# A transformer block on eight cores: the feed-forward in quarters, its gate in the second weights, residuals added by TensorE

### What is the reference?

```python
m = silu(mod) @ w_ada + b_ada               # shift, scale and gate, three times
h = _ln(x) * (1 + sc_msa) + sh_msa
x = x + _self_attn(h, w_qkv, b_qkv, w_so, b_so) * g_msa            # S
h = _ln(x) * (1 + sc_mca) + sh_mca
x = x + _topk_cross_attn(h, context, ...) * g_mca                  # X
h = _ln(x) * (1 + sc_mlp) + sh_mlp
u = h @ w_m1 + b_m1                                                # M: 256 -> 2048
a, b = u[..., :HID], u[..., HID:]                                  # HID = 1024
x = x + (silu(a) * b @ w_m2 + b_m2) * g_mlp                        # 1024 -> 256
# second layer, L: both inputs normalized and modulated, then attention
q = (_ada_ln(x, cond, Wss_q) @ Wq + bq); kv = (_ada_ln(ctx, cond, Wss_kv) @ Wkv + bkv)
x = x + (attention(q, kv) @ Wp + bp)
```

### What does the change do?

- The feed-forward goes in four quarters of 256 hidden columns, where it went in two halves. The tanh side and the halved linear side now both come from a; b stays in its PSUM bank and is the last factor.
- The gate of M is multiplied into w_m2 by POOL, 4 products (128x512) for each batch, and the part "gated" is gone.
- Four residuals (S of batch 0, X of both, M of batch 1) are added by PE: a product of the identity with x opens the sum in the bank, the output product goes onto it, statistics and normalization read the bank, and ACT copies it back to x afterwards (xcopy).
- The load list is split: gate M moves up, and the stores and loads of the gates stand ahead of m1a, m1b, m2, mods L, q L and out L.
- The planned times, and with them order and banks, are new on all engines; idle products are 512 wide where they were 128, and there are fewer of them. Some copies and sums move between ACT and DVE. The buffer "scores" is gone.

The diff, cut to its core (of the table DUE some lines that bear on this):

```diff
+QUARTERS = 4
+QB = HB // QUARTERS
...
-SP_LOADS = ("cond", "x", "cols", "mods S 1", "qk S", "v S", "ctx", "rows S", "gate biases", "gate S", "out S", "kv X",
-            "mods X", "q X", "rows", "gate X", "out X", "mods C", "kv L", "mods M", "m1a", "m1b", "gate M", "m2",
-            "mods L", "q L", "out L")
-LOADS = tuple(w for w in SP_LOADS if w not in ("cond", "cols", "rows S", "rows", "gate biases", "x", "ctx"))
+EARLY_LOADS = ("cond", "x", "cols", "mods S 1", "qk S", "v S", "ctx", "rows S", "gate biases", "gate S", "out S", "kv X",
+               "mods X", "q X", "rows", "gate X", "gate M", "out X", "mods C", "kv L", "mods M")
+LATE_LOADS = ("m1a", "m1b", "m2", "mods L", "q L", "out L")
+LOADS = tuple(w for w in EARLY_LOADS + LATE_LOADS
+              if w not in ("cond", "cols", "rows S", "rows", "gate biases", "x", "ctx"))
...
-    "idle 5": (7962, 96587,),
-    "idle 2": (43214, 46173, 56253, 99088,),
-    "idle 14": (51902,),
...
+    "idle 1": (6181, 42773,),
...
+    "res S": (22496,),
...
+    "xcopy S": (28370,),
...
+    "gate X": (35274,),
...
+    "gate_out X": (37712,),
...
+    "gate M": (39400,),
...
+    "gate_out M": (40659,),
...
+    "wgate X": (45227, 60659,),
...
+    "mods L": (49584,),
...
+    "wgate M 0": (50792, 73253,),
...
+    "mods_turn L": (51875,),
...
+    "pre X": (52180, 54254,),
...
+    "wgate M 3": (52866, 76675,),
+    "res X": (53048, 55040,),
+    "onorm X 0": (53208, 68947,),
...
+    "out X": (53553, 69546,),
+    "stats M": (54688, 70610,),
...
+    "wgate M 1": (55959, 68718,),
...
+    "xcopy X": (58124, 75283,),
+    "upa 3": (58304, 74589,),
...
+    "upb 3": (65591, 81263,),
...
+    "wgate M 2": (67483, 77910,),
...
+    "down 0": (68682, 83487,),
...
+    "down 3": (72644, 86079,),
+    "add M": (73708,),
+    "stats L": (74168, 87143,),
...
+    "res M": (None, 83055,),
...
+    "xcopy M": (None, 90046,),
...
+RES = [(k, n) for k in GATE for n in range(B) if planned(f"res {k}", n)]
+
+
+def new_x_bank(k, n):
+
+    return BANK[f"res {k}" if (k, n) in RES else "down 0" if k == "M" else f"out {k}", n][0]
...
+    **{("down 0" if k == "M" else f"out {k}", n): f"add {k}" for k in (*GATE, "L") for n in range(B) if (k, n) not in RES},
+    **{(f"res {k}", n): f"xcopy {k}" for k, n in RES},
...
-        w_gated = {k: sb(f"w_gated_{k}", P, B, CK, C) for k in "SX"}
+        w_gated = {**{k: sb(f"w_gated_{k}", P, B, CK, C) for k in "SX"}, "M": sb("w_gated_M", P, B, HB, C)}
...
-        scores = sb("scores", P, B, H, P)
...
         top_probs = x_norm["X"][:].rearrange("p b (h t) -> p b h t", t=TOPK)
-        sig_a = scores[:, :, 0:HB]
-        lin_b = scores[:, :, HB:2 * HB]
+        sig_a = probs[:, :, 0:HB]
+        half_a = probs[:, :, HB:2 * HB]
         glu = left[:, :, 0:HB]
...
+        def new_x_done(engine, k, n):
+
+            if (k, n) not in RES:
+                engine.wait_ge(x_done, nth(f"add {k}", n))
+            elif k == "M":
+                engine.wait_ge(down_done, nth(f"down {QUARTERS - 1}", n))
+            else:
+                engine.wait_ge(out_done, nth(f"out {k}", n))
+
+        def x_before(ln, n):
+
+            k = dict(X="S", M="X", L="M").get(ln)
+            if ln == "C":
+                return ctx_in[:, n]
+            return bank[new_x_bank(k, n)][:, 0:C] if (k, n) in RES else x[:, n]
...
-            for name in SP_LOADS:
+            for name in EARLY_LOADS:
                 dst, src, loaded = loads[name]
                 sp.dma_start(dst, src).then_inc(loaded, 16)
-            for i, k in enumerate("XM"):
+            for i, k in sorted(enumerate("XM"), key=lambda ik: nth(f"gate_out {ik[1]}", 0)):
                 sp.wait_ge(gate_ready, nth(f"gate_out {k}", 0))
                 for c in range(CK):
                     sp.dma_start(gates_dram[i, :, P * c:P * c + P],
                                  gate_rows[k][32 * c:32 * c + B]).then_inc(gates_stored[k], 16)
+            for i, k in enumerate("XM"):
                 sp.wait_ge(gates_stored[k], 16 * CK)
                 sp.dma_start(gates[:, GATE[k]], gates_dram[i].partition_broadcast(P)).then_inc(gates_loaded[k], 16)
+
+            for name in LATE_LOADS:
+                dst, src, loaded = loads[name]
+                sp.dma_start(dst, src).then_inc(loaded, 16)
             for n in Y_ORDER:
                 sp.wait_ge(x_done, nth("add L", n))
                 if name == "wgate":
...
+                    if k == "M":
+                        i = int(of[1])
+                        pool.wait_ge(w_loaded["m2"], 16)
+                        gate_loaded(pool, k)
+                        two = slice(QB * i, QB * i + QB)
+                        nc.gpsimd.tensor_tensor(w_gated["M"][:, n, two], w_m2[:, two],
+                                                gates[:, GATE[k], n].unsqueeze(1).broadcast_to([P, QB, C]),
+                                                ALU.mult).then_inc(w_gated_ready, 1)
+                        continue
...
+                    last = dict(X="S", M="X", L="M").get(k)
+                    if (last, n) in RES:
+                        pool.wait_ge(x_copied, nth(f"xcopy {last}", n))
+                    else:
+                        pool.wait_ge(norm_done, nth(f"norm {k}", n))
                     if k == "L":
...
+                if name == "xcopy":
+
+                    k = of[0]
+                    act.wait_ge(norm_done, nth(f"norm {dict(S='X', X='M', M='L')[k]}", n))
+                    nc.scalar.copy(x[:, n], bank[new_x_bank(k, n)][:, 0:C]).then_inc(x_copied, 1)
...
+                    to, function = (sig_a, ACT.Tanh) if name == "tanh" else (half_a, ACT.Identity)
+                    for j in range(QB):
+                        at = QB * i + j
+                        e = nc.scalar.activation(to[:, n, at], d[:, P * j:P * j + P], function, scale=0.5,
+                                                 bias=half_m1[:, at:at + 1])
+                    e.then_inc(tanh_done if name == "tanh" else half_a_done, 1)
...
-                        dve.wait_ge(x_done, nth(f"add {dict(X='S', M='X', L='M')[ln]}", n))
-                    nc.vector.bn_stats(ln_stats[:, m, n, 0:6], (ctx_in if ln == "C" else x)[:, n]).then_inc(bn_done, 1)
+                        new_x_done(dve, dict(X="S", M="X", L="M")[ln], n)
+                    nc.vector.bn_stats(ln_stats[:, m, n, 0:6], x_before(ln, n)).then_inc(bn_done, 1)
...
                     if k == "M":
-                        dve.wait_ge(gated_done, nth("gated", n))
-                        new = gated_m[:, n]
+                        dve.wait_ge(down_done, nth(f"down {QUARTERS - 1}", n))
                     else:
                         dve.wait_ge(out_done, nth(f"out {k}", n))
-                        new = bank[BANK[f"out {k}", n][0]][:, 0:C]
-                    nc.vector.tensor_tensor(x[:, n], new, x[:, n], ALU.add).then_inc(x_done, 1)
-                if name == "gated":
-                    gate_loaded(dve, "M")
-                    dve.wait_ge(down_done, nth("down 1", n))
-                    nc.vector.tensor_tensor(gated_m[:, n], bank[BANK["down 0", n][0]][:, 0:C], gates[:, GATE["M"], n],
-                                            ALU.mult).then_inc(gated_done, 1)
+                    nc.vector.tensor_tensor(x[:, n], bank[new_x_bank(k, n)][:, 0:C], x[:, n],
+                                            ALU.add).then_inc(x_done, 1)
                 if name == "swish":
                     i = int(of[0])
-                    s = sig_a[:, n, 4 * i:4 * i + 4].rearrange("p j t -> p (j t)")
+                    two = slice(QB * i, QB * i + QB)
+                    s = sig_a[:, n, two].rearrange("p j t -> p (j t)")
                     dve.wait_ge(tanh_done, nth(f"tanh {i}", n))
-                    dve.wait_ge(half_b_done, nth(f"half_b {i}", n))
+                    dve.wait_ge(half_a_done, nth(f"half_a {i}", n))
                     nc.vector.scalar_tensor_tensor(out=s, in0=s, scalar=1.0,
-                                                   in1=lin_b[:, n, 4 * i:4 * i + 4].rearrange("p j t -> p (j t)"),
+                                                   in1=half_a[:, n, two].rearrange("p j t -> p (j t)"),
                                                    op0=ALU.add, op1=ALU.mult).then_inc(swish_done, 1)
                 if name == "glu":
                     i = int(of[0])
-                    d = bank[BANK[f"upa {i}", n][0]]
+                    d = bank[BANK[f"upb {i}", n][0]]
                     dve.wait_ge(swish_done, nth(f"swish {i}", n))
-                    for j in range(4 * i, 4 * i + 4):
+                    dve.wait_ge(upb_done, nth(f"upb {i}", n))
+                    for j in range(QB):
+                        at = QB * i + j
                         e = nc.vector.scalar_tensor_tensor(
-                            out=glu[:, n, j], in0=d[:, P * (j % 4):P * (j % 4) + P],
-                            scalar=bias_cols[:, M1_COL + j:M1_COL + j + 1], in1=sig_a[:, n, j],
```

(204 more changed lines are left out.)

396 lines of the change are left out of this document (110 added, 286 removed).

### What did one profiled run look like?

How to read it: one execution, slowest core, us unless ns; L and a number is a source line. 1 busy time by engine, 2 the same in 40 slices (tenths; PEclk the granted TensorE clock), 3 DMA queues, 4 the chain that set the end, 5 groups by cost and what they waited for, 6 DMA issues and landing times.

```text
span 114.5 us, 2872 instructions; the slowest of 8 cores (112.3 to 114.5 us)
## 1 busy us (share of the span) xinstructions
PE 99.9 (87%) x928; PEld 82.6 (72%) x928; DVE 81.8 (71%) x340; ACT 74.9 (65%) x258; POOL 35.5 (31%) x70
## 2 busy tenths in 40 slices
PE   6999999949999989788895998879699879699990
PEld 6999788638896669465594997558499758477750
DVE  0361798656667999998989999997516296619931
ACT  4007669994992999976235998820247849956950
POOL 5040304960201018429998332211420001400010
PEclk9999999999999999999999999999999999999999
DMA  1999999999999945002000000000000000000101
GB/s 52 209 233 334 307 281 236 257 267 321 321 311 383 319 165 64 27 3 91 10 0 0 9 0 3 0 0 0 6 0 0 0 0 0 0 6 0 45 3 46
DMA packets 5086, 12.33 MB, mean 108 GB/s; under 512 B 776, under 2 KB 1360, under 8 KB 4944
## 3 DMA queue, kind: packets, MB, share of 16 engines
q1 hardware_dynamic: 4928, 11.89, 35.8%
q10 hardware_dynamic: 144, 0.26, 0.6%
HBM read 11.89 MB, written 0.27 MB: 106 GB/s over the span
## 4 chain that ended last, share of the span: by engine, by line
PE 54%; DVE 17%; ACT 13%; issue 8%; POOL 6%; DVEq 0%; POOLq 0%; ACTq 0%
PE bank L1245 8%; ACT probs L822 7%; PE bank L1150 7%; PE bank L1366 6%; PE bank L1321 5%; PE bank L1237 4%; PE bank L1341 4%; PE bank L1260 4%; PE bank L1357 4%; DVE left L1058 3%; PE bank L1375 3%; DVE left L1048 3%; DVE top L1053 3%; PE bank L1214 2%; DVE probs L1064 2%
## 5 line engine op out<-in xcount | busy, mean ns | idle before, releaser
L822 ACT ACTIVATE probs<-bank,minus_max 128x128 f32<-128x128 f32 x76 | 24.6, 385 | 5.7 <-DVE minus_max L1009 3.5
L1366 PE MATMUL bank<-h_t_S,w_m 128*128 128x128 f32 x128 | 15.3, 276 | 1.7 <-ACT h_t_S L763 1.7
L1366 PEld LDWEIGHTS bank<-h_t_S,w_m 128*128 128x128 f32 x128 | 14.7, 192 | 2.0 <-issue 2.0
L1321 PE MATMUL bank<-ident,probs 128*128 128x128 f32 x96 | 14.3, 278 | 2.1 <-DVE probs L1064 1.3
L844 ACT COPY probs_t<-bank 128x512 f32<-128x512 f32 x24 | 13.7, 623 | 3.7 <-PE bank L1321 3.5
L1321 PEld LDWEIGHTS bank<-ident,probs 128*128 128x128 f32 x96 | 10.6, 141 | 4.8 <-issue 2.7
L763 ACT ACTIVATE h_t_S<-bank,mod_all 128x128 f32<-128x128 f32 x16 | 6.4, 458 | 10.6 <-PE bank L1214 5.6
L725 POOL COPY inv_t<-inv 128x128 f32<-128x128 f32 x12 | 3.9, 328 | 27.0 <-DVE inv L1091 27.0
L669 POOL TENSOR_TENSOR ln_rstd<-ln_mv,minus_half 128x1 f32<-128x1 f32 x10 | 5.6, 559 | 20.4 <-DVE ln_mv L964 20.3
L1150 PE MATMUL bank<-ident 128*128 128x128 f32 x76 | 10.0, 278 | 0.8 <-ACT probs L822 0.7
L1009 DVE TENSOR_REDUCE minus_max<-bank 128x4 f32<-128x512 f32 x16 | 10.2, 682 | 0.4 <-PE bank L1260 0.3
(11 more groups left out here) (131 smaller groups left out, 208.3 us busy)
## 6 DMA issues: line engine op xcount, KB each, us to landing
w_m<-in_w_m1a SPq DMA_DIRECT2D x1, 1024.0 KB, 20.2
w_m<-in_w_m1b SPq DMA_DIRECT2D x1, 1024.0 KB, 22.3
w_m<-in_w_m SPq DMA_DIRECT2D x1, 1024.0 KB, 21.8
bias_rows<-in_bias_rows SPq DMA_DIRECT2D x1, 640.0 KB, 13.2
w_qkv<-in_w_qk_S SPq DMA_DIRECT2D x1, 512.0 KB, 6.4
w_kv_X<-in_w_kv_X SPq DMA_DIRECT2D x1, 512.0 KB, 9.5
w_mods_X<-in_w_mods_X SPq DMA_DIRECT2D x1, 512.0 KB, 10.4
w_mods_C<-in_w_mods_C SPq DMA_DIRECT2D x1, 512.0 KB, 15.7
```

The costliest lines, as they stand in the source:

```text
L822: e = nc.scalar.activation(probs[:, n, i], src[i], ACT.Exp, bias=minus_max[:, n, i:i + 1], accum_out=None if k == "X" else sums[:, n, at:a ...
L1321: e = nc.tensor.transpose(d[:, P * j:P * j + P], probs[:, n, SLOTS * g + j], ident[:])
L1366: e = nc.tensor.matmul(d[:, P * j:P * j + P], w_m1[:, c, at:at + P], h_t["M"][:, n, c], start=(c == 0), stop=(c == CK - 1))
```

### How fast was the old version?

| | us |
|---|---|
| time, median of 3 runs (116.08 to 116.95) | 116.38 |
| span of the profiled execution, slowest core (all cores 112.3 to 114.5) | 114.5 |
| busy PE / DVE / ACT / POOL in the span | 99.9 / 81.8 / 74.9 / 35.5 |
| busy PE / DVE from 30 to 46 us | 15.4 / 13.6 of 16 |
| busy PE / DVE from 46 to 78 us | 27.0 / 31.2 of 32 |
| busy PE / DVE from 78 to 92 us | 12.5 / 6.3 of 14 |
| busy PE / DVE from 92 to 115 us | 17.6 / 13.6 of 23 |
| chain of work that ended last, by engine | PE 54%, DVE 17%, ACT 13%, issue 8%, POOL 6% |

### What was predicted before the run?

Taking DVE (full 46 to 78 us), then a PE, ACT and DVE chain of batch 1 as bounds, it took 3.4 us of gains off 116.4 and added 1.2 us for POOL and late loads: 114.2 us, range 111.4 to 117.6.

### Did it help?

The edit cost 11.6% of the run time.

The changed kernel takes 130.18 us (median of 4 runs, 130.01 to 130.36), the kernel before beside it 116.66 us: ratio 1.116, 95% interval 1.110 to 1.122. It is 13.5 us slower, far outside the forecast range.

The account below looks back on a forecast made before the run.

Parts of the forecast that it names:

- What bounds the kernel: DVE full from 46 to 78 us, then a PE, ACT and DVE chain carrying batch 1 sets the end.
- The late loads: Last 3.5 MB wait until M's gate, near 42 us; mods L lands near 56; costs 1.2 us together with POOL's products.
- the prediction's stated way to the other side: PE waits 4 to 5 us at mods L, full DVE loses as much: 117.8 us; slower by over 1% had 0.22.
- Quarters, gate and add: Batch 1's feed-forward: quarters shorten the 7.0 us from first products by 1.5 us; dropping gate product and add saves 1.0 us.
- The last attention: Its new order may give 0.5 us.
- The add of the cross-attention: Batch 1 saves one more add there, 0.45 us.
- the fear about POOL: POOL's 8 gate products, 10 us, stand between small parts others wait for; 1.2 us together with the late loads.

### Why was the prediction wrong?

The forecast was 114.2 us (111.4 to 117.6); the changed kernel took 130.2. The main cause of the slowdown is a stall of the in-order engines on loads that the change itself made late, 9.1 us, and beside it ten opening idle products four times as wide, 5.8 us. With both taken back and all else of the change kept, the kernel took 115.8 us against 116.5 for the kernel before; with the loads alone put back 121.1 us, with the idle products alone 124.4 us, with neither 130.2 us.

- **What bounds the kernel** (DVE full from 46 to 78 us, then a chain of batch 1 to the end): right. It is why a stall in the middle is not caught up: DVE stood 10.8 us, and from the statistics of M of batch 0 on the median core was 10.0 to 10.6 us later at every landmark than with the loads put back.
- **The late loads, priced at 1.2 us together with POOL:** this is the step that failed most. The prediction put the gate of M near 42 us, the landing of mods L (the load w_mods_L) near 56, and PE's arrival there at the same time. In the kernel with only the idle products narrow again, the gate's stores were issued at 42.8, the first late load at 44.6, mods L at 46.8; PE was ready for it at 53.5 and its product started at 62.0. The guess for the gate was good. But from gate to landing it was 19 us instead of 14 (1.8 to the first load, 2.2 of issuing three loads ahead, 15 from issue to landing), and PE came 2.5 us earlier than thought. Together that is the wait of 8.5 us. The mis-sized term is the transfer: the prediction took 3.5 MB at 311 to 383 GB/s, 10 us; from the first late issue to the landing of mods L it was 17.3. In the changed kernel the DMA engines moved only 109 to 170 GB/s from 51 to 55 us, while the two gate loads (issued from 49.7 us on) were in flight, and 281 to 381 from 55 to 67 us; two further loads, 0.5 MB, shared that time. A stall at mods L was also the prediction's stated way to the other side, priced at a 4 to 5 us wait and 117.8 us: right in kind, half in size. All six loads were put back together, and POOL too stood 5.1 us for one of them, w_m2. That mods L is the one that held the kernel is read from the trace, where it ended the last of these waits; it was not tested alone.
- **The opening products, priced at nothing:** the sum has no term for them, though the diff shows them going from 128 to 512 columns with their number kept at ten. Alone in the kernel before they cost 6.3 us: 11.9 us of products where there were 4.4, ahead of the first real product, which moved from 5.3 to 12.8 us.
- **Quarters, gate and add, 2.5 us in the feed-forward:** nearly right. It takes 17.2 us for 19.15 on every core, 1.9 us less. Gate and add gave the 1.0 us in full: the statistics start 0.04 us behind the last product instead of 1.1. The other 0.9 stand for the forecast 1.5: the second products now end 3.9 us behind the first ones instead of 7.0, but these end 2.3 us later, as batch 0's work (2.2 us of query and score products for its last attention) moved in among them.
- **The last attention, forecast 0.5 us faster:** the sign was wrong, it takes 0.5 us longer. The q product starts 3.8 us behind the statistics, before 3.4: normalization out of PSUM takes 0.55 us for 0.41, and a transpose of batch 0 (0.33 us) now stands between the value products that PE runs first.
- **The add of the cross-attention, forecast 0.45 us, and POOL's gate products:** with both parts taken back the median core reaches the statistics of M of batch 1 0.8 us later than before, so the 0.45 us are not seen there. With POOL's 10.4 us of gate products left out besides, it reaches them 0.8 us earlier than before. So the fear about POOL was right at that landmark, by 1.6 us; in the time of the slowest core this is not resolved.
- **The clock, priced at nothing:** the diff takes idle products out of the middle ("idle 14" at 51.9 us, "idle 2" at 56.3), and the sum has no term for it. In the kernel before all cores had the full clock from 62 to 71 us; with the loads alone put back the eight cores had 0.71 to 0.86, and with both parts taken back two of them had 1.00, four 0.81 and two 0.62. From the statistics of X to those of M of batch 1 the two at 1.00 took 36.0 and 36.1 us and the two at 0.62 37.8 and 38.0, where the kernel before took 36.3. Idle products put back into the middle gave every core the full clock there, and the median of this stretch fell from 37.4 to 36.5 us, though half of the cores still took 37.0 to 37.4; that kernel took 116.3 us in all. So the clock held some 0.9 us of the middle. That the time would give it back was not shown.

### What carries over to other kernels?

A load that stands behind a wait in its issuer's order is as late as that wait plus all loads between. Before a wait is put into a load list, find the first consumer of each load behind it, in the order of the in-order engine that consumes it: here a small product for a late stage (the modulation of the last layer, w_mods_L), needed early only because of its place in PE's order, held PE for 8.8 us. Idle products that keep the clock up are time on an engine: count them by their length and the first real product they delay, not by their number. And compare landmarks over all cores: they split a change with several parts into stretches that each show their own gain or loss. Where the cores agree, as in the feed-forward of batch 1, this resolves a tenth of a microsecond; where they don't, sort them by their granted clock first.

### What did the runs show of the hardware?

- The rows grant the full clock from 0 to 6 us, but PE's products there took about twice their later time. Window of the kernel after (PE, PEld, DVE, ACT, POOL, clock, DMA share, GB/s):

```profile
0.00:6.00 6.00, 4.96 (x6) 2.19 (x7) 1.90 (x12) 1.49 (x2) 1.70 (x14) 1.00 0.58 124
```

  That is 0.83 us for a record of 512 columns (a product is two records), at a granted clock of 1.00; at 13.38 us two of them took 0.86 together, until the next product started. The 20 records of 128 columns in the kernel before took 0.22 us each there, later ones 0.11. The Trainium skill, page "TensorE: Matmul & The Clock Gate", section "What's actually happening", says that the budget of the warm-up is time and not a number of matmuls. The runs agree: PE kept the slow pace for the first 6 wide records in one kernel and for the first 20 narrow ones in the other. The first eight records of real products took 1.08 us at 5.47 us, behind ten narrow idle products, and 1.05 us at 12.49 us, behind ten wide ones, so the further 7 us of idle products did not make them faster.
- The granted clock differed from core to core in the same program: with late loads and idle products taken back it was 0.57 from 62 to 70 us on one core and 1.00 on another.
- The granted clock fell while PE stood: from 60 to 66 us of the changed kernel PE ran nothing and the clock was 0.60 on average, and four transposes of the same kind took 1.12 us behind the stall for 0.63 ahead of it.
- While PE and DVE of the changed kernel stood and waited, the loads ran at 345 and 286 GB/s (slices 20 and 21 of its page), no faster than beside busy engines in the kernel before (311 to 383 in slices 10 to 14 of its page).
